# Both heads' query projections ahead of P times V, with the maxima and the exponentials regrouped, in an attention kernel

## The edit

Three orders are altered inside the loop, one on each of three engines; no instruction is added, dropped or resized.

```diff
--- before.py
+++ after.py
@@ -575,8 +575,8 @@
                 if t == 1:
                     project_v(1, [0], FIRST + LAST)
                 project_q(t + LEAD, 0)
+                project_q(t + LEAD, 1)
                 prob_value(t - 1)
-                project_q(t + LEAD, 1)
                 if t == 1:
                     project_v(1, [1], FIRST + LAST)
                 else:
@@ -706,8 +706,8 @@
                 parts = step_parts(t)
                 probs_high(t - 1)
                 exponents(t, 0)
+                exponents(t, 1)
                 attn_high(t - 1)
-                exponents(t, 1)
                 if t == 1:
                     values_high(1, 0)
                 for what, u in parts:
@@ -949,10 +949,10 @@
             cos_q(LEAD)
             add_q(LEAD)
             for t in range(1, STEPS):
+                row_maxima(t)
                 probs_low(t - 1)
                 if t == 2:
                     values_low(1, 1)
-                row_maxima(t)
                 if ROUTE <= t < ROUTE + 4:
                     (route_rank, route_choose, route_weigh, route_split)[t - ROUTE]()
                 normalise_rows(t)
```

## The program it belongs to

```python
xn = layernorm(x)                                   # x: 8 x 256 x 512
q, k, v = xn @ wq.T, xn @ wk.T, xn @ wv.T           # 32 query heads, 8 key/value heads of 128
q, k = rotary(q), rotary(k)                         # each k, v head serves 4 query heads
scores = q @ k.T / sqrt(128)
scores = scores * key_scale                         # only in rows >= 107; columns 0..34: 0.5, 35..106: 1.5
probs = softmax(scores + causal)
s = (probs @ v) @ wo.T
g = silu(top2_of_4_experts_lora(xn))                # router, rank 16
out = x + s * g
```

## The kernel as it stood

| | before |
|---|---|
| three timed runs | 193.73, 205.08, 205.33 us; median 205.08 |
| profiled execution | 194.29 us; its slowest core's span 192.5 us, the other cores from 190.1 us |
| busy share of the span | TensorE 93%, VectorE 71%, GpSimd 51%, ScalarE 49% |
| granted TensorE clock | 0.986 to 1.000 on the eight cores |
| chain of waits, by engine | VectorE 53%, TensorE 15%, ScalarE 13%, DMA 7%, issue 6% |

### Its profile

The page is one execution under the profiler, slowest core; times in us unless marked ns, Lnnn a source line. Parts: engine busy times, 40 slices in busy tenths (PEclk is TensorE's granted clock), DMA queues, the critical chain, the costliest instruction groups (busy, mean ns, idle before and its releaser), DMA issues.

```text
span 192.5 us, 3145 instructions; the slowest of 8 cores (190.1 to 192.5 us)
## 1 busy us (share of the span) xinstructions
PE 179.3 (93%) x1128; PEld 157.9 (82%) x1128; DVE 136.3 (71%) x266; ACT 94.5 (49%) x217; POOL 97.9 (51%) x58
## 2 busy tenths in 40 slices
PE   7769899999999999998999899999998999998990
PEld 7659699889888799987898789888997999876770
DVE  2748476749595969877896869594959595957733
ACT  2244649174724655293529271838164724267510
POOL 3515997919280848356633845193709390431400
PEclk9999999999999999999999999999999999999999
DMA  6699999243336161806071524334020303000003
GB/s 163 205 250 360 289 289 374 83 163 111 109 109 167 20 197 39 220 18 188 33 223 49 138 82 138 138 107 114 7 106 0 112 0 109 0 0 3 0 0 111
DMA packets 7664, 23.22 MB, mean 121 GB/s; under 512 B 864, under 2 KB 1248, under 8 KB 7648
## 3 DMA queue, kind: packets, MB, share of 16 engines
q1 hardware_dynamic: 7648, 23.01, 38.9%
HBM read 22.49 MB, written 0.52 MB: 120 GB/s over the span
## 4 chain that ended last, share of the span: by engine, by line
DVE 53%; PE 15%; ACT 13%; DMA 7%; issue 6%; POOL 3%; SPq 2%; DVEq 0%; ACTq 0%; POOLq 0%
ACT s_ps L652 9%; DVE rot_q L783 9%; DVE probs L834 7%; DMA raw_v<-w_v 7%; DVE pT_lo L840 5%; DVE q_ps L774 5%; DVE q_full L791 5%; PE y_ps L541 5%; DVE attn_lo L844 4%; DVE minus_max L820 4%; DVE rot_k L798 3%; DVE minus_max L822 3%; POOL wv_lo L271 3%; DVE s_ps L818 2%; PE y_ps L411 2%
## 5 line engine op out<-in xcount | busy, mean ns | idle before, releaser
L271 POOL TENSOR_TENSOR wq_lo<-raw_q,wq_hi 128x1024 fp32r<-128x1024 f32 x15 | 35.9, 2393 | 59.4 <-ACT wq_hi L609 54.8
L652 ACT ACTIVATE s_ps<-s_ps,minus_max 128x128 f32<-128x128 f32 x64 | 25.3, 397 | 47.4 <-DVE minus_max L822 47.4
L271 POOL TENSOR_TENSOR wo_lo<-raw_o,wo_hi 128x1024 fp32r<-128x1024 f32 x16 | 38.0, 2376 | 15.8 <-ACT wo_hi L609 15.8
L361 PE MATMUL q_ps<-xT_hi,wq_hi 128*128 128x256 f32 x120 | 31.0, 289 | 4.6 <-DVE q_full L791 2.8
L361 PE MATMUL q_ps<-xT_lo,wq_hi 128*128 128x256 f32 x120 | 30.0, 283 | 0.0
L361 PEld LDWEIGHTS q_ps<-xT_hi,wq_hi 128*128 128x128 f32 x120 | 22.7, 189 | 5.7 <-issue 3.6
L541 PE MATMUL y_ps<-wo_hi,attn_hi 128*128 128x512 f32 x64 | 25.8, 403 | 0.3 <-DVE attn_lo L844 0.3
L541 PE MATMUL y_ps<-wo_lo,attn_hi 128*128 128x512 f32 x64 | 25.4, 397 | 0.0
L541 PE MATMUL y_ps<-wo_hi,attn_lo 128*128 128x512 f32 x64 | 25.3, 395 | 0.0
L828 DVE RECIPROCAL row_inv<-row_sum 128x4 f32<-128x4 f32 x16 | 2.8, 178 | 30.7 <-ACT s_ps L652 30.7
L660 ACT ACTIVATE pT_hi<-s_ps 128x768 fp32r<-128x768 f32 x16 | 13.0, 812 | 22.4 <-PE s_ps L497 22.2
(11 more groups left out here) (131 smaller groups left out, 372.0 us busy)
## 6 DMA issues: line engine op xcount, KB each, us to landing
raw_q<-w_q SPq DMA_DIRECT2D x16, 512.0 KB, 4.1
raw_o<-w_o SPq DMA_DIRECT2D x16, 512.0 KB, 4.0
raw_k<-w_k SPq DMA_DIRECT2D x8, 256.0 KB, 4.6
raw_v<-w_v SPq DMA_DIRECT2D x2, 512.0 KB, 13.1
spare<-w_v SPq DMA_DIRECT2D x2, 512.0 KB, 12.0
x_sb<-x SPq DMA_DIRECT2D x2, 256.0 KB, 2.9
tab<-tables SPq DMA_DIRECT2D x1, 320.0 KB, 10.5
tab<-tables SPq DMA_DIRECT2D x1, 256.0 KB, 10.0
```

Of the source, the lines that this page charges most:

```text
L271: nc.gpsimd.tensor_tensor(dst, src, hi.bitcast(F32), ALU.subtract).then_inc(done, 1)
L361: yield i, lambda: nc.tensor.matmul(dst, parts[w][:, c, :], xs[:, c, :], start=(i == 0), stop=(i == len(passes) - 1))
L652: a = nc.scalar.activation(s, s, ACT.Exp, bias=minus_max[:, rows, h:h + 1], accum_out=row_sum[:, rows, h:h + 1])
```

## Expected

The prediction took TensorE, busy 93% of the span, as the bound, with 3.4 us of loop waits for VectorE as the cap. From 194.0 us, 3.2 us recovered gave 190.8 us, range 187.8 to 202.5.

## Measured

Run time went down by 3.6%.

The kernel after takes 186.73 us (median of six runs, 186.12 to 187.27) against 193.65 us before (193.56 to 194.20, four runs beside it). The ratio is 0.9638, 95% interval 0.9608 to 0.9668. The slowest core's span is 184.4 us in the profiled execution, the other cores' from 183.1 us.

The account below looks back on a forecast made before the run.

Parts of the forecast that it names:

- the cap: TensorE in the loop: its waits for VectorE's results, together 3.4 us, limit the gain; 3.2 us taken as recovered.
- the ring: Steady loop: VectorE's chain closes on itself, with a 2.27 us wait for ScalarE's exponentials in a step of 10.99 us.
- the two pieces: VectorE's chain: low probabilities (0.87 us) and ScalarE's attention high part (0.49 us) come off, about 1.36 us a step.
- the 17.7 us that the ring alone would allow: Loop: about 1.36 us a step saved over 13 steps, if VectorE alone set the pace.
- the second projection covers the later low probabilities: TensorE before P times V: second projection (about 1.4 us) and earlier slack roughly cover low probabilities some 1.5 us later.
- The rival cause: TensorE's order: both projections in a row is what gains; posed with the experiments, no chance given.

## Afterwards

### Why the prediction was wrong

The main cause: before the change a ring set the pace of every step in the steady loop: VectorE hands its maxima to ScalarE, waits for the exponentials, and works through its list to the next maxima. The change brought this ring below TensorE's own list of work, which now sets the pace. Two steps took 20.18 us and take 19.26 us; of the chain of waits VectorE and ScalarE had 53% and 13%, and now TensorE has 85%. The piece that did most of it is ScalarE's: the attention's high part, 0.49 us, stood between the two heads' exponentials while VectorE waited for both. With that one move alone the kernel took 187.78 us instead of 193.93, about 6.2 of the 7.0 us that the whole change brought.

**The step that failed is the size of the cap.** The prediction saw the ring, priced what the change takes off it (0.87 + 0.49 us a step; VectorE's wait did fall from 2.27 to 0.92 us), and rightly held that TensorE would become the limit. It then took the most that TensorE could give back from the waits for VectorE that the profile lists inside the loop, 3.4 us, and forecast 3.2 us of gain; about 7.0 were measured. Two things were missing.

First, the listed idle time of TensorE is shorter than the time lost in a stand, a stretch in which it waits. Idle time is counted from the recorded end of the matmul ahead, but when TensorE does not wait, the next matmul starts before that end. The timeline of TensorE in the kernel before, at the start of a projection that waited, and in the kernel after, where it did not:

```profile
107.04 0.38 PE L488 MATMUL s_ps<-k_full,q_full 128*128 128x128 f32 x2
108.07 0.36 PE L361 MATMUL q_ps<-xT_hi,wq_hi 128*128 128x256 f32 x1 [0.64 <-DVE q_full L791]
```

```profile
102.70 0.38 PE L488 MATMUL s_ps<-k_full,q_full 128*128 128x128 f32 x2
102.84 0.36 PE L361 MATMUL q_ps<-xT_hi,wq_hi 128*128 128x256 f32 x1
```

Without a wait the projection starts 0.14 us behind the start of the scores, 0.24 us before their recorded end. From start to start the stand cost 1.03 - 0.14 = 0.89 us; the bracket says 0.64. Counted from start to start on core 5, whose start had no delay, TensorE's stands ahead of the projections add up to about 4.1 us where 2.8 are listed, and the waits of the first steps for the attention's and the probabilities' low parts to about 1.4 us where 0.6 are listed. The busy time tells the same: TensorE's 1128 matmuls were busy 179.3 us before and 176.8 us after, though not one of them changed: in a stand the recorded ends count as busy.

The Trainium skill, page "Perfetto Trace Analysis", section "Identifying the Most-Contended Engine", says that matmul busy time is a poor measure of how close a kernel is to the peak because matmuls are pipelined, and to look at the matmul work done against the peak and at the weight loads' busy share instead. This trace agrees on which share to read: the busy time of the weight loads stayed, 157.9 and 158.0 us, and its share of the span rose from 82% to 86%, while the matmuls' 93% before looked nearly full.

Second, the two last pairs after the loop, whose order is unchanged, ran about 0.9 us faster on core 5 (from the first of their scores to the end of the last matmul 22.5 us before, 21.5 after), because TensorE no longer waits for VectorE in them. Before, the profile lists two waits of 0.3 us there, for the probabilities and for the attention's low part; the prediction left them out. From the first transposed probabilities to the last output projection, TensorE on that core took 156.0 us before and 149.2 after, that is 6.8 us less: 4.1 + 1.4 + 0.9, and some 0.4 us that is spread over the steps.

**The weighing of the two pieces was off as well.** The sum gave the low probabilities, 0.87 us a step, more than the high part, 0.49 us. But the ring stood only 0.9 us over TensorE's list for two steps. ScalarE's 0.49 us a step takes about 1 us off the two and closes the gap alone: with it as the only move two steps took 19.32 us. With the low probabilities put back ahead of the maxima, the kernel still took 188.11 us, so hiding them is worth about 1.4 us; on core 5 some 0.9 us of it lie in two steps in which VectorE also has work for the router.

**What was right.** The ring and the pieces taken off it. That TensorE caps the gain below the 17.7 us that the ring alone would allow: with VectorE's cosine multiplication left out on top of the change, 0.70 us a step, the time stayed at 186.41 us. That the second projection covers the later low probabilities: TensorE lists no wait for them after the change. The covering is needed: with P times V back between the projections it waited 10.5 us for them, and the kernel took 200.99 us.

**The rival cause** was TensorE's new order itself. It falls: the kernel before, with its three old orders but without the cosine multiplication in the loop, took 186.91 us, as fast as the kernel after. The old order on TensorE cost nothing as soon as VectorE was quick enough. The other two moves together need ScalarE's all the same, since with ScalarE's old order put back the kernel took 206.13 us: the high part then waited for the later P times V, and the second head's exponentials waited behind it. What TensorE's or VectorE's move would do alone was not run.

### What to carry to other kernels

When two engines hand work to each other once a step and one of them shows the same wait in every step, add up the ring and compare its length with the list of the engine that looks full; what is taken off the ring comes back until the next list is met: here 0.49 us taken off each of two steps made the two 0.86 us shorter. Size that list by the distance from start to start of its blocks where it does not wait, not by its busy share or by its listed idle time. In a list in program order, see first whether work that nobody needs yet stands between two pieces that another engine waits for together.

### What the runs showed of the hardware

A stand of TensorE ahead of a projection cost about 0.25 us more than its listed idle time (0.89 against 0.64 us): without a wait the projection starts 0.24 us before the recorded end of the scores ahead of it, and this part of the stand counts as busy. The granted clock was 0.986 to 1.000 of the 2.4 GHz level on the eight cores both before and after, so it has no part in the difference.
